# Re-ordered step lists for all five engines in a fused graph-attention, attention and mixture-of-experts kernel

## The edit

The order of the names in the lists of all five engines and all three tables is changed. Each list holds the same steps as before; no instruction, buffer, wait or amount of data is added or removed. The ORDER table in full, and of the other tables the lists of GpSimd and SyncE (the other lists of FILLING and DRAINING are re-ordered in the same way, and left out here):

```diff
 FILLING = {
...
     "pool": """
-        F.s.6 T.ms T.sc.0 T.sc.1 F.s.7 E.s.0 T.sc.2 N.nx T.sc.3 T.sc.4 E.s.1 E.s.2 T.sc.5 G.ot T.sc.6 T.sc.7 E.s.3 M.na E.s.4 E.s.5
+        T.ms F.s.6 T.sc.0 F.s.7 T.sc.1 E.s.0 N.nx E.s.1 T.sc.2 T.sc.3 T.sc.4 T.sc.5 E.s.2 T.sc.6 E.s.3 T.sc.7 G.ot E.s.4 M.na E.s.5
...
 }

 ORDER = {
     "pe": """
-        T.yT F.x.7 G.h T.wo F.u.7 F.t.6 G.st T.f G.p1.0 F.d.6 E.x.0 A.hN T.lg T.lt E.u.0 G.p1.1 G.o1.0 F.t.7 T.rank A.q F.d.7 E.x.1 E.u.1
-        E.t.0 E.x.2 G.v1.0 G.p1.2 E.u.2 E.d.0 G.o1.1 A.k E.t.1 G.v1.1 E.x.3 G.p1.3 E.u.3 E.d.1 G.o1.2 A.s2.0 E.x.4 E.t.2 G.v1.2 E.u.4 E.d.2
-        A.s2.1 E.t.3 E.x.5 A.o2.0 G.o1.3 E.u.5 A.s2.2 G.v1.3 A.v2.0 E.x.6 E.d.3 A.o2.1 G.ot E.t.4 A.s2.3 A.v2.1 E.u.6 A.o2.2 E.d.4 A.v2.2
-        E.t.5 A.o2.3 E.d.5 A.v2.3
+        T.yT F.x.7 G.h T.wo F.u.7 F.t.6 G.st T.f G.p1.0 F.d.6 T.lg A.hN G.p1.1 F.t.7 T.lt E.x.0 A.q E.u.0 F.d.7 T.rank G.o1.0 E.x.1 E.u.1
+        G.p1.2 E.x.2 G.v1.0 E.t.0 E.u.2 E.d.0 G.o1.1 A.k G.v1.1 E.x.3 E.t.1 G.p1.3 E.u.3 E.d.1 G.o1.2 A.s2.0 E.x.4 E.t.2 G.v1.2 E.u.4 E.d.2
+        A.s2.1 E.t.3 E.x.5 A.o2.0 G.o1.3 E.u.5 A.s2.2 A.v2.0 E.d.3 A.o2.1 G.v1.3 E.t.4 E.x.6 A.s2.3 A.v2.1 E.u.6 A.o2.2 G.ot E.d.4 A.v2.2
+        E.t.5 A.o2.3 E.d.5 A.v2.3
     "act": """
-        F.x.7 G.h F.u.7 G.st F.t.6 T.f T.wo T.lt E.x.0 G.p1.0 T.lg A.hN G.o1.0 E.u.0 F.t.7 A.v E.x.1 E.u.1 E.t.0 E.x.2 G.p1.1 G.v1.0 E.u.2
-        G.o1.1 A.kk E.t.1 E.x.3 G.v1.1 G.p1.2 A.kh E.u.3 G.o1.2 E.x.4 E.t.2 A.s2.0 E.u.4 G.p1.3 G.v1.2 E.x.5 A.s2.1 E.u.5 G.o1.3 A.o2.0
-        E.t.3 G.v1.3 A.v2.0 T.rank A.s2.2 A.o2.1 E.x.6 E.t.4 A.v2.1 A.s2.3 A.o2.2 A.v2.2 E.t.5 E.u.6 A.o2.3 A.v2.3
+        F.x.7 T.rank G.h F.u.7 G.st F.t.6 T.f T.wo T.lt A.hN F.t.7 E.x.0 G.p1.0 T.lg E.u.0 A.v G.o1.0 E.x.1 E.u.1 E.x.2 G.v1.0 E.t.0 G.p1.1
+        E.u.2 G.o1.1 A.kk G.v1.1 E.x.3 E.t.1 G.p1.2 A.kh E.u.3 G.o1.2 E.x.4 E.t.2 A.s2.0 E.u.4 G.v1.2 G.p1.3 E.x.5 A.s2.1 G.o1.3 A.o2.0
+        E.t.3 E.u.5 A.v2.0 A.s2.2 G.v1.3 E.x.6 A.o2.1 E.t.4 A.v2.1 A.s2.3 A.o2.2 E.u.6 A.v2.2 E.t.5 A.o2.3 A.v2.3
     "dve": """
-        T.yT N.nx T.wo G.sp F.u.7 A.z F.g.7 G.c.0 F.d.6 G.p1.0 T.lg T.rank E.u.0 G.c.1 E.g.0 G.p1.1 F.d.7 E.u.1 E.g.1 A.q E.d.0 G.c.2 E.u.2
-        G.p1.2 E.g.2 A.kk A.kh G.c.3 E.d.1 E.u.3 E.g.3 A.s2.0 G.p1.3 E.d.2 E.u.4 E.g.4 A.s2.1 T.tab E.u.5 A.s2.2 E.d.3 G.ot E.g.5 A.s2.3
-        M.na E.d.4 A.rb E.u.6 E.g.6 E.d.5
+        T.yT N.nx T.wo G.sp F.u.7 A.z F.g.7 G.c.0 F.d.6 G.p1.0 G.c.1 T.lg E.u.0 T.rank E.g.0 G.p1.1 E.u.1 F.d.7 E.g.1 A.q G.c.2 E.d.0 E.u.2
+        G.p1.2 E.g.2 A.kk A.kh E.d.1 E.u.3 E.g.3 A.s2.0 G.c.3 G.p1.3 E.d.2 E.u.4 A.s2.1 E.g.4 T.tab A.s2.2 E.d.3 E.u.5 E.g.5 A.s2.3 G.ot
+        E.d.4 E.u.6 A.rb M.na E.g.6 E.d.5
     "pool": """
-        T.ms F.s.6 T.sc.0 F.s.7 E.s.0 T.sc.1 T.sc.2 N.nx T.sc.3 E.s.1 E.s.2 T.sc.4 T.sc.5 G.ot E.s.3 T.sc.6 T.sc.7 M.na E.s.4 E.s.5
+        T.ms F.s.6 F.s.7 T.sc.0 E.s.0 E.s.1 T.sc.1 T.sc.2 T.sc.3 N.nx T.sc.4 E.s.2 T.sc.5 T.sc.6 T.sc.7 E.s.3 G.ot E.s.4 M.na E.s.5
     "sp": """
-        N.nx F.l.7 E.l.0 E.l.1 E.l.4 E.l.2 T.f E.l.6 E.l.5 E.l.3
+        F.l.7 E.l.0 E.l.3 N.nx E.l.1 E.l.2 E.l.5 E.l.4 E.l.6 T.f
...
 }

 DRAINING = {
...
     "pool": """
-        T.ms T.sc.0 F.s.6 T.sc.1 T.sc.2 N.nx T.sc.3 T.sc.4 F.s.7 E.s.0 T.sc.5 E.s.1 E.s.2 E.s.3 G.ot T.sc.6 T.sc.7 E.s.4 E.s.5 M.na
+        T.ms N.nx F.s.6 T.sc.0 T.sc.1 T.sc.2 T.sc.3 T.sc.4 T.sc.5 F.s.7 T.sc.6 T.sc.7 E.s.0 E.s.1 E.s.2 E.s.3 G.ot E.s.4 E.s.5 M.na
     "sp": """
-        F.l.7 E.l.0 E.l.1 E.l.5 E.l.4 E.l.3 N.nx E.l.2 E.l.6 T.f
+        F.l.7 E.l.0 E.l.1 E.l.5 E.l.2 E.l.6 T.f E.l.3 E.l.4 N.nx
 }
```

More of the change, by code:

```diff
@@ L60 @@
     "pe": """
[L61 to L64, removed]
+        F.x.7 T.yT F.u.7 F.t.6 G.h E.x.0 F.d.6 T.wo F.t.7 T.f E.u.0 F.d.7 A.hN G.st T.lg E.x.1 T.lt E.u.1 E.t.0 A.q G.p1.0 E.d.0 T.rank
@@ L65 @@
+        E.x.2 E.u.2 G.p1.1 A.k G.p1.2 G.o1.0 E.x.3 E.t.1 E.u.3 A.s2.0 E.x.4 G.v1.0 E.d.1 G.p1.3 G.o1.1 A.s2.1 A.o2.0 E.t.2 G.v1.1 E.u.4
+        E.d.2 G.o1.2 A.v2.0 E.x.5 G.v1.2 E.t.3 E.u.5 G.o1.3 E.d.3 A.s2.2 G.v1.3 A.o2.1 E.t.4 E.x.6 G.ot E.u.6 A.v2.1 A.s2.3 A.o2.2 E.d.4
+        A.v2.2 E.t.5 A.o2.3 A.v2.3 E.d.5""".split(),
     "act": """
-        F.x.7 F.u.7 F.t.6 G.h E.x.0 F.t.7 T.f E.u.0 T.wo T.lt A.hN E.x.1 T.lg A.v G.st E.u.1 T.rank E.t.0 E.x.2 A.kk E.u.2 G.p1.0 E.x.3
-        A.kh G.o1.0 E.t.1 G.p1.1 E.u.3 G.v1.0 A.s2.0 E.x.4 E.t.2 G.o1.1 G.p1.2 A.o2.0 G.v1.1 E.u.4 G.p1.3 G.o1.2 E.x.5 A.s2.1 G.v1.2 E.u.5
@@ L68 @@
-        E.t.3 G.o1.3 A.v2.0 G.v1.3 A.o2.1 A.s2.2 E.x.6 A.v2.1 A.o2.2 E.u.6 A.s2.3 E.t.4 A.v2.2 E.t.5 A.o2.3 A.v2.3""".split(),
+        F.x.7 F.u.7 F.t.6 G.h E.x.0 F.t.7 T.wo E.u.0 T.f T.lt A.hN E.x.1 G.st T.lg E.t.0 E.u.1 A.v E.x.2 T.rank A.kk E.u.2 G.p1.0 E.x.3
+        A.kh G.o1.0 E.t.1 E.u.3 G.p1.1 E.x.4 G.v1.0 A.s2.0 G.o1.1 G.p1.2 A.o2.0 E.t.2 G.v1.1 E.u.4 G.p1.3 E.x.5 G.o1.2 A.s2.1 G.v1.2 E.t.3
+        E.u.5 A.v2.0 G.o1.3 G.v1.3 A.o2.1 E.x.6 A.s2.2 E.t.4 A.v2.1 A.o2.2 A.s2.3 A.v2.2 E.u.6 E.t.5 A.o2.3 A.v2.3""".split(),
@@ L69 @@
     "dve": """
-        T.yT F.u.7 F.g.7 F.d.6 T.wo G.sp N.nx A.z E.u.0 F.d.7 E.g.0 T.lg A.q E.u.1 G.c.0 E.d.0 T.rank E.g.1 G.p1.0 A.kk G.c.1 E.u.2 A.kh
-        E.g.2 G.p1.1 G.c.2 A.s2.0 E.u.3 E.d.1 G.p1.2 E.g.3 G.c.3 G.p1.3 E.u.4 E.d.2 A.s2.1 E.g.4 T.tab A.s2.2 E.u.5 G.ot A.s2.3 E.g.5 E.d.3
-        M.na E.u.6 E.g.6 A.rb E.d.4 E.d.5""".split(),
+        F.u.7 T.yT F.d.6 F.g.7 T.wo G.sp N.nx E.u.0 F.d.7 A.z E.g.0 T.lg E.u.1 G.c.0 E.g.1 A.q T.rank G.p1.0 G.c.1 A.kk E.d.0 E.u.2 A.kh
+        E.g.2 G.p1.1 G.c.2 E.u.3 A.s2.0 E.d.1 G.p1.2 G.c.3 G.p1.3 E.g.3 E.u.4 E.g.4 A.s2.1 E.d.2 E.d.3 E.u.5 A.s2.2 E.g.5 T.tab G.ot A.s2.3
@@ L73 @@
+        E.d.4 E.u.6 A.rb M.na E.d.5 E.g.6""".split(),
     "pool": """
-        F.s.6 T.ms T.sc.0 T.sc.1 F.s.7 E.s.0 T.sc.2 N.nx T.sc.3 T.sc.4 E.s.1 E.s.2 T.sc.5 G.ot T.sc.6 T.sc.7 E.s.3 M.na E.s.4 E.s.5""".split(),
+        T.ms F.s.6 T.sc.0 F.s.7 T.sc.1 E.s.0 N.nx E.s.1 T.sc.2 T.sc.3 T.sc.4 T.sc.5 E.s.2 T.sc.6 E.s.3 T.sc.7 G.ot E.s.4 M.na E.s.5""".split(),
     "sp": """
-        F.l.7 E.l.0 N.nx E.l.1 E.l.3 E.l.2 E.l.6 E.l.5 E.l.4 T.f""".split(),
+        F.l.7 E.l.0 N.nx E.l.1 T.f E.l.2 E.l.5 E.l.6 E.l.3 E.l.4""".split(),
@@ L88 @@
-        E.t.3 G.v1.3 A.v2.0 T.rank A.s2.2 A.o2.1 E.x.6 E.t.4 A.v2.1 A.s2.3 A.o2.2 A.v2.2 E.t.5 E.u.6 A.o2.3 A.v2.3""".split(),
+        F.x.7 T.rank G.h F.u.7 G.st F.t.6 T.f T.wo T.lt A.hN F.t.7 E.x.0 G.p1.0 T.lg E.u.0 A.v G.o1.0 E.x.1 E.u.1 E.x.2 G.v1.0 E.t.0 G.p1.1
+        E.u.2 G.o1.1 A.kk G.v1.1 E.x.3 E.t.1 G.p1.2 A.kh E.u.3 G.o1.2 E.x.4 E.t.2 A.s2.0 E.u.4 G.v1.2 G.p1.3 E.x.5 A.s2.1 G.o1.3 A.o2.0
+        E.t.3 E.u.5 A.v2.0 A.s2.2 G.v1.3 E.x.6 A.o2.1 E.t.4 A.v2.1 A.s2.3 A.o2.2 E.u.6 A.v2.2 E.t.5 A.o2.3 A.v2.3""".split(),
@@ L89 @@
     "dve": """
-        T.yT N.nx T.wo G.sp F.u.7 A.z F.g.7 G.c.0 F.d.6 G.p1.0 T.lg T.rank E.u.0 G.c.1 E.g.0 G.p1.1 F.d.7 E.u.1 E.g.1 A.q E.d.0 G.c.2 E.u.2
-        G.p1.2 E.g.2 A.kk A.kh G.c.3 E.d.1 E.u.3 E.g.3 A.s2.0 G.p1.3 E.d.2 E.u.4 E.g.4 A.s2.1 T.tab E.u.5 A.s2.2 E.d.3 G.ot E.g.5 A.s2.3
-        M.na E.d.4 A.rb E.u.6 E.g.6 E.d.5""".split(),
+        T.yT N.nx T.wo G.sp F.u.7 A.z F.g.7 G.c.0 F.d.6 G.p1.0 G.c.1 T.lg E.u.0 T.rank E.g.0 G.p1.1 E.u.1 F.d.7 E.g.1 A.q G.c.2 E.d.0 E.u.2
+        G.p1.2 E.g.2 A.kk A.kh E.d.1 E.u.3 E.g.3 A.s2.0 G.c.3 G.p1.3 E.d.2 E.u.4 A.s2.1 E.g.4 T.tab A.s2.2 E.d.3 E.u.5 E.g.5 A.s2.3 G.ot
@@ L93 @@
+        E.d.4 E.u.6 A.rb M.na E.g.6 E.d.5""".split(),
     "pool": """
-        T.ms F.s.6 T.sc.0 F.s.7 E.s.0 T.sc.1 T.sc.2 N.nx T.sc.3 E.s.1 E.s.2 T.sc.4 T.sc.5 G.ot E.s.3 T.sc.6 T.sc.7 M.na E.s.4 E.s.5""".split(),
+        T.ms F.s.6 F.s.7 T.sc.0 E.s.0 E.s.1 T.sc.1 T.sc.2 T.sc.3 N.nx T.sc.4 E.s.2 T.sc.5 T.sc.6 T.sc.7 E.s.3 G.ot E.s.4 M.na E.s.5""".split(),
     "sp": """
-        N.nx F.l.7 E.l.0 E.l.1 E.l.4 E.l.2 T.f E.l.6 E.l.5 E.l.3""".split(),
+        F.l.7 E.l.0 E.l.3 N.nx E.l.1 E.l.2 E.l.5 E.l.4 E.l.6 T.f""".split(),
@@ L100 @@
     "pe": """
[L101 to L104, removed]
+        T.yT F.x.7 G.h T.wo F.t.6 F.u.7 T.f A.hN T.lg T.lt A.q G.st T.rank G.p1.0 F.d.6 F.t.7 E.x.0 G.p1.1 E.u.0 F.d.7 E.x.1 E.u.1 E.t.0
@@ L105 @@
+        G.o1.0 E.x.2 E.u.2 E.d.0 E.x.3 E.t.1 A.k G.p1.2 E.u.3 E.d.1 E.x.4 G.v1.0 E.t.2 G.p1.3 E.u.4 E.d.2 A.s2.0 G.o1.1 E.t.3 E.x.5 A.s2.1
+        G.v1.1 A.o2.0 G.o1.2 A.v2.0 E.u.5 E.d.3 G.v1.2 A.s2.2 E.t.4 E.x.6 G.o1.3 A.o2.1 A.s2.3 G.v1.3 A.v2.1 E.u.6 A.o2.2 G.ot E.d.4 E.t.5
+        A.v2.2 A.o2.3 E.d.5 A.v2.3""".split(),
     "act": """
-        G.h F.t.6 A.hN T.f T.rank T.lt T.wo A.v T.lg F.x.7 G.st F.u.7 E.x.0 F.t.7 E.u.0 E.x.1 G.p1.0 E.u.1 E.t.0 E.x.2 E.u.2 E.x.3 E.u.3
-        A.kk E.t.1 G.o1.0 G.p1.1 E.x.4 G.v1.0 A.kh E.t.2 E.u.4 E.t.3 A.s2.0 G.p1.2 G.o1.1 E.x.5 A.o2.0 G.v1.1 A.s2.1 E.u.5 G.o1.2 G.p1.3
@@ L108 @@
-        A.v2.0 G.v1.2 E.x.6 G.o1.3 A.o2.1 G.v1.3 A.s2.2 A.v2.1 E.u.6 E.t.4 A.o2.2 A.s2.3 A.v2.2 E.t.5 A.o2.3 A.v2.3""".split(),
+        F.x.7 G.h T.wo T.f T.lt A.hN F.t.6 T.lg G.st F.u.7 A.v T.rank E.x.0 F.t.7 E.u.0 E.x.1 G.p1.0 E.u.1 E.x.2 E.t.0 E.u.2 G.o1.0 E.x.3
```

(12 more changed lines are left out.)

## The program it belongs to

```python
x = x + gnn(layernorm(x), adj)            # e = leaky(a_src + a_dst'), masked softmax, alpha @ h
x = x + ffn(layernorm(x))
# ffn(x):
h = rmsnorm(x, ln1); q, k, v = h @ wq.T, h @ wk.T, h @ wv.T      # rope on q and k
y = softmax(causal(q k' / sqrt(32))) @ v
x = x + y @ wo.T
flat = rmsnorm(x, ln2)
probs = softmax(flat @ router_w.T); tp, ti = top_k(probs, 2); weights = tp / (sum(tp) + 1e-9)
for e in range(8):                        # hidden size 341
    out = out + weights[:, e] * ((silu(flat @ w1[e].T) * (flat @ w3[e].T)) @ w2[e].T)
return x + out
```

## Where the time went without the edit

| | |
|---|---|
| median of 3 runs | 1682.09 us (1679.77 to 1682.76) |
| profiled execution | 1672.37 us, span 1670.6 us |
| TensorE matmul busy (PE) | 1442.3 us, 86% |
| VectorE busy (DVE) | 1249.1 us, 75% |
| ScalarE busy (ACT) | 1153.7 us, 69% |
| GpSimd busy (POOL) | 932.0 us, 56% |
| chain that ended last | PE 41%, DVE 15%, issue 9%, DMA 4% |

### Profiler output for the unedited kernel

The page is one execution under the profiler, slowest core; times in us unless marked ns, Lnnn a source line. Parts: engine busy times, 40 slices in busy tenths (PEclk is TensorE's granted clock), DMA queues, the critical chain, the costliest instruction groups (busy, mean ns, idle before and its releaser), DMA issues.

```text
span 1670.6 us, 38798 instructions
## 1 busy us (share of the span) xinstructions
PE 1442.3 (86%) x9942; PEld 996.9 (60%) x9942; DVE 1249.1 (75%) x4207; ACT 1153.7 (69%) x4422; POOL 932.0 (56%) x849
## 2 busy tenths in 40 slices
PE   5666889999999999999999999999999998776775
PEld 3434556666666666666666666666666665444553
DVE  4667778888878888888888888888888886555222
ACT  4676767777778777777777777777788775652322
POOL 2133555666566666666666666666666665444333
PEclk9989999999999999999999999999999998998878
DMA  6011212323222222222223322222223232122221
GB/s 177 16 40 46 44 32 55 60 57 60 56 55 58 52 56 58 57 49 50 58 58 59 59 57 59 55 58 54 55 57 58 41 60 43 25 38 44 28 33 19
DMA packets 158737, 87.58 MB, mean 52 GB/s; under 512 B 32661, under 2 KB 154173, under 8 KB 158269
## 3 DMA queue, kind: packets, MB, share of 16 engines
q0 software_dynamic: 46208, 34.51, 14.1%
q1 hardware_dynamic: 111357, 50.40, 11.7%
q10 hardware_dynamic: 960, 0.20, 0.1%
HBM read 41.65 MB, written 43.40 MB: 51 GB/s over the span
## 4 chain that ended last, share of the span: by engine, by line
PE 41%; DVE 15%; issue 9%; DMA 4%; POOL 2%; ACT 2%; SPq 0%; DVEq 0%; POOLq 0%; ACTq 0%
PE bank L1172 7%; PE bank L1151 6%; PE bank L985 6%; PE bank L1155 4%; PE bank L1076 4%; PE bank L1165 3%; DMA out<-ys,xt 3%; PE bank L1101 2%; PE bank L1095 2%; PE bank L1138 1%; DVE hg L942 1%; DVE ub L787 1%; PE bank L1074 1%; DVE z L733 1%; DVE hu L950 1%
## 5 line engine op out<-in xcount | busy, mean ns | idle before, releaser
L472 POOL DMA_INDIRECT out<-ys,xt x264 | 421.0, 1595 | 429.6 <-DMA out<-ys,xt 206.3
L456 POOL DMA_INDIRECT routed<-fx,slot x256 | 261.0, 1020 | 174.2 <-issue 74.3
L1151 PE MATMUL bank<-w_s,xT 128*128 x528 | 221.1, 501 | 47.5 <-ACT xT L632 26.7
L1172 PE MATMUL bank<-w_s,hsT 128*128 (+1 forms) x1584 | 237.5, 288 | 19.5 <-ACT hsT L639 14.6
L1172 PEld LDWEIGHTS bank<-w_s,hsT 128*128 128x128 f32 (+1 forms) x1584 | 215.8, 198 | 59.3 <-issue 44.4
L942 DVE SCALAR_TENSOR_TENSOR hg<-sg,bank 128x341 f32<-128x341 f32 x264 | 133.8, 507 | 104.3 <-ACT sg L626 83.3
L575 ACT ACTIVATE p<-ub,nm 128x128 f32<-128x128 f32 x512 | 199.2, 400 | 15.2 <-DVE nm L792 13.6
L1155 PE MATMUL bank<-w_s,xT 128*128 x528 | 201.7, 465 | 1.7 <-DVE hu L950 1.3
L626 ACT ACTIVATE sg<-bank,xt 128x341 f32<-128x341 f32 x264 | 144.4, 547 | 78.4 <-PE bank L1151 76.6
L586 ACT ACTIVATE p<-bank,nm 128x128 f32<-128x128 f32 x512 | 180.7, 368 | 10.0 <-DVE nm L798 6.7
L638 ACT ACTIVATE hsT<-bank 128x256 f32<-128x256 f32 x264 | 103.0, 390 | 100.6 <-PE bank L1165 91.0
(11 more groups left out here) (182 smaller groups left out, 3134.7 us busy)
## 6 DMA issues: line engine op xcount, KB each, us to landing
xt<-routed SPq DMA_DIRECT2D x264, 65.5 KB
xT_in<-in_xt SPq DMA_DIRECT2D x32, 256.0 KB
xs<-in_x SPq DMA_DIRECT2D x32, 256.0 KB
out<-bs SPq DMA_DIRECT2D x32, 256.0 KB
out<-ys,xt POOLq DMA_INDIRECT x264
routed<-fx,slot POOLq DMA_INDIRECT x256
w_s<-in_w SPq DMA_DIRECT2D x2, 1364.0 KB
adj<-in_adj SPq DMA_DIRECT2D x32, 64.0 KB
```

The lines of the kernel that those rows point to most:

```text
L456: pool.indirect_dma_start(routed, bass.IndirectOffsetOnAxis(slot[p][:, i:i + 1], 0), fx[i // GB][p][:, i % GB, :], None).then_inc(S[f"sc{p ...
L472: pool.indirect_dma_start(out_rows, bass.IndirectOffsetOnAxis(xt[r][:, C:C + 1].bitcast(I32), 0), ys[r][:], None, compute_op=ALU.add, **bo ...
L1151: pe.matmul(h1_p[:, 0:HID], xT[q][:], w1_s[:, bass.ds(e, 1), :].rearrange("c a n -> c (a n)"), start=True, stop=True).then_inc(S["h1"], 1)
L1172: last = pe.matmul(y_p[:, 0:C], hsT[r % 2][0:n, c, :], w2_s[0:n, bass.ds(e, 1), c, :].rearrange("p a c -> p (a c)"), start=c == 0, stop=c ...
```

## On the chip

Run time went up by 5.9%.

The changed kernel took 1778.7 us (median of 9 runs, 1773.43 to 1787.44) against 1681.3 us for the kernel before (1670.11 to 1689.55): a ratio of 1.059, 95% interval 1.056 to 1.062. It is 97 us slower, and the time lies far above the range of 1650 to 1697 us. The profiled execution has a span of 1781.6 us, 111 us more than that of before.

A forecast was written before the change was run, and what follows sets the result against it. TensorE was taken to bound the middle, latency the ends. Waits removed, 1.0 us a pass, less 0.6 us of new waiting gave 0.4 us in 25 passes, 10 us: 1682.1 - 10 = 1672 us, range 1650 to 1697.

The forecast's parts named there:

- TensorE bounds the middle: Middle passes: TensorE busy 280.56 of 300 us; a new order can gain at most some 73 us over 25 passes.
- Two waits go, 1.0 us in each pass: TensorE's waits at T.lt (9.1 us) and ahead of L1151 (12.6 us) go: 21.7 us over 22 passes.
- 0.6 us in each pass comes back through the routing chain: TensorE newly waits at the second matmul of E.u.1 for tile 0's gate, 0.6 us in each pass.
- The wait for the weighed tile (ys) stays as it is: TensorE's wait in front of L1165, 11.2 us, stays unchanged.
- "The later output step G.ot stalls VectorE as well": Within the slower case: later G.ot also stalls VectorE; no separate size given.
- the other side: Tile 1 waits about 1.6 us against 1.0 removed, and G.ot stalls VectorE: 15 us slower, 1697 us; chance of slower 0.33.
- Nothing said of the lists of GpSimd and SyncE: The forecast gave no term for the new orders on GpSimd and SyncE.
- Nothing added for the fill and the drain: Fill and drain: rearranged waits with no clear sign, so nothing was added.

## Looking back

### Why the prediction was wrong: it summed waits near the edit and left out the loop of x1 and the loads

**The main cause.** The loads of the next group's input xs go out 4.9 us later in the pass (37.3 us behind the transpose of the logits in place of 32.4), and two changes in the middle lists hold them back at once.

The first is the output step of graph attention (G.ot). It stands five places later on TensorE and, on VectorE, behind the maximum of the last scores (A.s2.3). VectorE's output og comes at 34.8 us in place of 29.8, and GpSimd's sum x1, ahead of which the loads may not start, at 35.6 in place of 30.7. The second is SyncE's list: two loads of expert tiles (E.l.0 and E.l.3), which wait for scatters of GpSimd, now stand ahead of the loads of xs. Each alone would hold the loads nearly as long: SyncE still waited for x1 only 3.2 us between 400 and 1400 us, at most 0.4 us in a pass. With x1 alone early, at 33.9 us, they went out at 37.4; with the loads of xs alone put first on SyncE again they waited for x1 and went out at 37.2.

Before the change xs had landed some 2.6 us before VectorE asked for it (out at 32.4, 3.3 us to land as measured in the changed kernel, asked for at 38.3). Now VectorE waits for it in 17 passes between 400 and 1400 us, 21.4 us in all, and holds up what stands behind it. The graph attention's transpose on TensorE that hangs on this (G.st) starts 43.7 us into the pass in place of 41.2, after a wait that came to 0.2 us between 400 and 1400 us and now comes to 24.3. That is 2.5 of the 3.1 us by which the 17 passes became longer (48.4 us in place of 45.3).

With only the middle table put back, the changed kernel took 1693 us in place of 1779, so the loss lies in the order of the middle passes. With the late G.ot alone (and the statistics of x1, which must follow it) the old kernel went from 1681 to 1801 us. There the loads of xs stand ahead of the tile loads, and it was for the tiles that TensorE waited, 63.4 us: a late x1 is enough for a loss of this size, by the one path or the other.

**What the middle costs.** Of the 84 us that the profiled middle is longer, 56.5 us are idle time of TensorE (127.3 in place of 70.8 over 25 passes) and 27.5 us are the same matmuls taking longer, at a mean granted clock of 0.98 in place of 1.00. In that stretch the clock fell to its lower level 13 times, shortly, in place of once. By the Trainium skill's page "TensorE: Matmul & The Clock Gate", in Part 1, the clock gate passes half or all of the pulses, 1.2 or 2.4 GHz, and nothing between. The trace agrees: its clock records know only these two. How much clock goes with idle time is no fixed share: with G.ot's path early and SyncE's load moved up, TensorE idled 140.6 us in the middle, more than in the changed kernel, and its matmuls took 1065.4 us, 7 more than before the change, with 5 falls.

**Step by step.** *TensorE bounds the middle*: right, 94% busy before. But that told only what could be gained (70.8 us of idle time), while nothing in it limits a loss.

*Two waits go, 1.0 us in each pass*: they went. The wait for the copied logits (9.1 us between 400 and 1400 us) and the one ahead of the first up projection (12.6 us) no longer appear.

*0.6 us in each pass comes back through the routing chain*: right in size, one step earlier than told. The wait was expected at the second up projection of tile 1 and came at the transpose of tile 1 (E.x.1), which waits for the first half of tile 0's gate: it rose from 3.8 to 15.6 us, 0.6 us in each of some 21 passes. The chain itself, in the one pass read, shrank from 7.1 to 6.1 us, where 0.6 us less was expected. Near the edit the new order is a little better, as forecast.

*The wait for the weighed tile (ys) stays as it is*: the number held by luck, 11.2 against 12.5 us. The wait that was meant, at the first tile of the pass, went away (9.5 us before, none after). In its place came one of 12.1 us at the transpose of tile 5, since VectorE weighs tile 4 behind the late G.ot.

*"The later output step G.ot stalls VectorE as well", told as the other side*: this is the step that failed. The forecast has no term for it, and the 15 us of the other side are used up by the routing chain alone (1.6 - 1.0 us in 25 passes), so the late G.ot was put at nothing, without a reason. The place was seen and the price was not. The stall of VectorE there was 71.2 us against 10.0, and it isn't the price either: with TensorE's half of the step early again it was gone and the kernel took 1781.3 us, as slow as without it, while VectorE waited 72.6 us ahead of the weighing in place of 28.9. What had to be followed was what x1 releases: the loads, and from there the next pass.

*Nothing said of the lists of GpSimd and SyncE*: the same step, from the other end. The tile loads put ahead of the loads of xs hold these until 37.4 us even where x1 is early.

*Nothing added for the fill and the drain*: missed by about 13 us (the changed kernel with the old middle table put back took 1693.0 us against 1680.3). In the traces the fill is 22 us longer, and 18 us of these are the same matmuls at a lower granted clock (199.1 us busy in 279 us at 0.88, against 180.8 in 257 us at 0.95).

**Why no partial undo gave it back.** Three things must be over before the load of xs goes out after the change: x1, the scatter E.s.3 (for the tile load E.l.3, now ahead of it on SyncE) and T.sc.7 (for E.l.0, also ahead). In the changed kernel they start on GpSimd at 35.6, 32.7 and 31.5 us, and the two scatters land some 3.3 and 2.2 us after their start. Whichever is moved up pushes another back, since all three stand in one list of GpSimd. With x1 at 30.2 us and E.s.3 at 34.2 the load went out at 39.1 us and the kernel took 1845.7 us; with E.l.3 behind the load as well it went out at 37.1 us, 1768.7 us. With SyncE's load first it waited for x1, and the expert tiles behind it were late (1842.2 us). With GpSimd's old list T.sc.7 came at 38.0 us, the load at 43.3 and the kernel took 1968.2 us. Where the load went out at 32.4 us the pass took 45.2 or 45.3 us, and in no other run did it go out before 36.2 us or the pass take less than 48.1 us.

**What stays open.** How the 86 us divide is argued and not shown. Of TensorE's waits between 400 and 1400 us, which rose from 58.5 to 103.7 us, the late load's at G.st is the largest (24.3 us), the one for the tile weighed behind G.ot is 12.1 us, and two more have grown from 0.2 us each: 14.5 us ahead of attention's last products (L1101), near the end of the pass, and 13.1 us ahead of transposes (L985), 7.0 us of these early in the pass. They are nearly equal paths side by side: with the statistics of xs moved off the loop the kernel took 1766.3 us and waited 31.4 us for ys; with the standstill at G.ot nearly gone (10.4 us) but the load late it took 1768.7 us. A kernel without both and with the rest of the new order was not run, nor one with the new order and without the late starts of the last section, which come with GpSimd's new list.

### What to carry to other kernels

In a software pipeline of fixed lists, look at what each moved step releases on other engines and in the next pass, and compare the slack of that path (here 2.6 us, between xs landing and being asked for) with the distance moved (here 5 us); the sum of waits near the edit says nothing of it. A DMA queue is such a list too: a load with an early condition behind one with a late condition goes out late, and two names swapped on SyncE were worth 77 us (1845.7 against 1768.7). Busy share bounds what a new order can win and never what it can lose. Putting lists back engine by engine did not work here: the five lists are one schedule, and three of the partial undos in the changed kernel were slower than the change itself, one by 190 us.

### What the runs showed of the hardware

TensorE's results were taken up late in the changed kernel, in a way that the kernel before hardly shows. Counted are instructions of VectorE and ScalarE between 400 and 1400 us that stood idle for a result of TensorE and started more than 0.4 us after the modelled end of the matmul. There were 78 in the changed kernel, 75.9 us in all, and 1 in the kernel before. One case:

```profile
805.96 0.60 PE L985 MATMUL bank<-ident,ogT 128*128 128x128 f32 x4
808.60 0.69 DVE L808 TENSOR_TENSOR og<-bank,ri 128x512 f32<-128x512 f32 x1 [3.73 <-remote]
```

```profile
806.58 1.61 POOL L472 DMA_INDIRECT out<-ys,xt  x1 [0.30 <-issue]
```

The transposes of og ended at 806.56 us by the model, the update of their semaphore is recorded at 808.51, and VectorE's L808, idle for 3.73 us, started at 808.60, 0.4 us after GpSimd's indirect DMA instruction had ended at 808.19. The lateness thus stands in a record of its own and not in the start of L808 alone. Whether the matmuls ended later than modelled or only the update came late, the trace doesn't tell.

In the changed kernel L808 started late in this way in all 21 passes, 26.9 us in all. These 1.3 us a pass are a part of the 5.0 us by which og comes later; with the late G.ot alone in the old kernel, where L808 has no such delay, og came 3.8 us later. Of the 78 cases 62 overlap the fifth or sixth indirect DMA of an unbroken row on GpSimd.

Such delays go with GpSimd's list. The changed kernel and its variants that keep the new order of scatters have 56 to 82 of them, 47 to 84 us, also where G.ot breaks up the row (70 and 63). With GpSimd's old list in the changed kernel there were 14, 8.1 us, and in the kernels with the old list throughout 1 to 3. They are not needed for a loss: the kernel before with the late G.ot alone was 121 us slower with 1 of them, and the changed kernel with GpSimd's old list was slower still. But no run takes them alone out of the changed kernel, so their share in its loss is not shown, and what causes them was not found.
